# Graph attention and experts on one core: counts read back early, attention's first tiles fetched in the projection, ten weight blocks split in attention

**Trace summary.** How to read it: one execution, slowest core, us unless ns; L and a number is a source line. 1 busy time by engine, 2 the same in 40 slices (tenths; PEclk the granted TensorE clock), 3 DMA queues, 4 the chain that set the end, 5 groups by cost and what they waited for, 6 DMA issues and landing times. The chain is left out here.

```text
span 1712.4 us, 22112 instructions
## 1 busy us (share of the span) xinstructions
PE 1370.9 (80%) x7252; PEld 1213.9 (71%) x7253; DVE 1103.6 (64%) x2075; ACT 469.1 (27%) x836; POOL 198.6 (12%) x297
## 2 busy tenths in 40 slices
PE   2878998756999849999999983999986137878875
PEld 1335665246999849999999983899983125878765
DVE  6777776536999659899899943333324778344542
ACT  2011111131221234554555433322202200333421
POOL 3001001100000000000000003000000400334443
PEclk9557998667999969999999995999995555889997
DMA  7001232175443296522122017612104303255442
GB/s 199 11 19 47 87 92 65 52 191 148 154 133 92 76 228 161 148 75 82 53 75 82 23 45 210 163 56 60 49 9 138 110 2 95 74 193 172 153 147 73
DMA packets 82433, 173.01 MB, mean 101 GB/s; under 512 B 16212, under 2 KB 45136, under 8 KB 80848
## 3 DMA queue, kind: packets, MB, share of 16 engines
q1 hardware_dynamic: 57656, 116.15, 23.5%
q10 hardware_dynamic: 18692, 32.71, 6.9%
q0 software_dynamic: 6000, 23.05, 4.1%
HBM read 128.32 MB, written 49.99 MB: 104 GB/s over the span
## 5 line engine op out<-in xcount | busy, mean ns | idle before, releaser
L1092 PE MATMUL at_acc<-at_h,at_q 125*125 125x193 f32 x2400 | 396.0, 329 | 30.2 <-DVE at_q L1048 18.2
L1092 PEld LDWEIGHTS at_acc<-at_h,at_q 125*125 125x125 f32 x2400 | 395.1, 189 | 31.1 <-issue 18.4
L999 ACT ACTIVATE at_e<-at_e,src_score 125x1250 f32<-125x1250 f32 x120 | 160.6, 1338 | 183.6 <-DVE at_e L1036 183.4
L1036 DVE SCALAR_TENSOR_TENSOR at_e<-at_d_bc,src_score 125x1250 f32<-125x1250 f32 x120 | 181.3, 1513 | 29.4 <-DMA at_d_bc<-dd_dram 29.4
L1048 DVE SCALAR_TENSOR_TENSOR at_q<-at_e,at_cntt 125x1250 f32<-125x1250 f32 x120 | 174.3, 1453 | 6.4 <-DMA at_cntt<-cntt_dram 5.8
L864 DVE CUSTOM_DVE_ANT_0 pj_junk<-as_bc,far 125x1250 bf16<-125x1250 f32 x120 | 166.8, 1454 | 14.9 <-PEq L672 14.9
L395 PE MATMUL ps_c<-b1h,a1h 125*128 x476 | 148.8, 456 | 33.2 <-DVE b1h L579 29.4
L395 PEld LDWEIGHTS ps_c<-b1h,a1h 125*128 x476 | 53.4, 117 | 113.4 <-issue 91.2
L1255 PE MATMUL mx_acc<-mx_w_hi,mx_emb_hi 128*125 128x384 f32 x360 | 95.3, 346 | 3.4 <-DVE mx_emb_lo L1206 2.3
L1137 POOL TENSOR_TENSOR mx_w_lo<-mx_w,mx_w_hi 128x768 fp32r<-128x768 f32 x9 | 19.3, 2145 | 660.7 <-ACT mx_w_hi L1186 660.7
L579 DVE TENSOR_TENSOR b1h<-cols_q,col_t 125x1252 f16 x119 | 95.8, 805 | 0.0
(11 more groups left out here) (295 smaller groups left out, 2353.4 us busy)
## 6 DMA issues: line engine op xcount, KB each, us to landing
ex_w<-in_w_dram SPq DMA_DIRECT2D x16, 1152.0 KB, 6.7
at_d_bc<-dd_dram SPq DMA_DIRECT2D x12, 1093.8 KB
h_dram<-pj_ht ACTq DMA_DIRECT2D x30, 337.8 KB
agg_dram<-at_agg SPq DMA_DIRECT2D x12, 840.0 KB
mx_a_in<-agg_dram ACTq DMA_DIRECT2D x30, 336.0 KB
enc_w<-in_W_dram SPq DMA_DIRECT2D x24, 384.0 KB, 3.0
mx_w<-in_W_out_dram SPq DMA_DIRECT2D x18, 384.0 KB, 3.6
at_h<-h_dram ACTq DMA_DIRECT2D x2, 3377.5 KB
```

What stands on the lines that cost most here:

```text
L999: act.activation(e[:, T % EB, :], e[:, T % EB, :], ACT.Exp, bias=src_score2[:, l, i, h:h + 1]).then_inc(e_made, 1)
L1036: dve.scalar_tensor_tensor(out=e[:, T % EB, :], in0=d_bc[:, n % 2, 0, :], scalar=src_score[:, l, i, h:h + 1], in1=d_bc[:, n % 2, 1, :], op ...
L1092: last = pe.matmul(acc[:, bank(n, b), o * CH:(o + 1) * CH], q[:, T % QB, j * P:(j + 1) * P], h_sb[:, (l * NT + i) * H + h, :], start=(i == ...
```

**Timings so far.**

| What | Value |
|---|---|
| Median time | 1714.42 us |
| The profiled execution's own time | 1714.1 us |
| Span of its profile | 1712.4 us |
| Busy: TensorE, VectorE, ScalarE, GpSimd | 1370.9, 1103.6, 469.1, 198.6 us |
| 355 to 384 us (counts read back and turned): granted TensorE clock, DMA rate | 0.74, 249 GB/s |
| 384 to 399 us (turned counts stored): the same | 0.50, 219 GB/s |
| 399 to 575 us (projection): the same | 0.99, 121 GB/s |
| 620 to 1015 us (attention): the same | 0.99, 90 GB/s |
| 1040 to 1075 us (mixing's weights): the same | 0.68, 207 GB/s |

**Reference program.**

```python
def gat_conv(x, src, dst, W, a_src, a_dst, b):          # N 1250, D 768, H 4, C 192; 40000 edges and loops
    h = (x @ W).reshape(N, H, C)
    as_n = (h * a_src).sum(-1)
    ad_n = (h * a_dst).sum(-1)
    e = leaky_relu(as_n[src] + ad_n[dst], 0.2)
    m = segment_max(e, dst)
    p = exp(e - m[dst])
    s = segment_sum(p, dst)
    alpha = p / (s[dst] + 1e-16)
    return segment_sum(alpha[:, :, None] * h[src], dst).reshape(N, H * C) + b

x1 = relu(layernorm(x) @ W_ah + b_ah)
xs = [relu(gat_conv(x1, src, dst, W[l], a_src[l], a_dst[l], b[l])) for l in range(3)]
x = x + relu(concatenate(xs, axis=1) @ W_out + b_out)   # W_out is 2304 x 768
x = x + ffn(layernorm(x))                               # 8 experts, 2 * 1250 places
```

**Change tried.** Three things are moved. Nine of the ten count tiles are read back inside the counting, once their pieces are stored, into memory that the encoder's turned input held; `turn_counts` reads only the tenth, and its end no longer waits for the store of the turned table: ScalarE waits for it at the head of `project`. In the projection's last layer SyncE fetches the turned counts and the first head's destination scores into the places where attention wants them; `attend` loads `h` of the first layer in five pieces in place of three. From the 77th tile of attention on, every fourth tile ScalarE loads a block of `W_out`, ScalarE and VectorE split it (ten blocks in all), into the memory of the first two layers' `h`, so that the first split waits until TensorE has used tile 79 (counted from 0). `mix` loads and splits the other eight, the low parts all on VectorE, where GpSimd made half of them.

```diff
+        far = nc.alloc_sbuf_tensor_at("far", [P, NT, N], BF16, offset=behind)
+        as_bc = nc.alloc_sbuf_tensor_at("as_bc", [P, 2, N], F32, offset=behind + AS_AT)
+        cntt_out = nc.alloc_sbuf_tensor_at("tc_out", [P, NT, N], U16, offset=behind + CNTT_AT)
...
                     b2, k = i // 2, i % 2
                     sp.wait_ge(bucket_copied, i + 3)
                     sp.dma_start(cnt_dram[i * 128:(i + 1) * 128, :], cnt_sb[:, k, :]).then_inc(stored[k], 16)
+                    for j in COUNTS_AT.get(i, ()):
+                        last = (P * (j + 1) - 1) // BD
+                        sp.wait_ge(acc_full, NBLK * KD)
+                        sp.wait_ge(stored[0], 16 * (last // 2 + 2))
+                        sp.wait_ge(stored[1], 16 * ((last + 1) // 2 + 1))
+                        load_counts(sp, j, cnt, cnt_dram, cnt_in)
...
+        cntt = nc.alloc_sbuf_tensor_at("at_cntt", [P, NT, N], U16, offset=behind + CNTT_AT)
+        d_first = nc.alloc_sbuf_tensor_at("at_d_first", [P, 2, N], F32, offset=behind + CNT_AT)
...
+AS_AT = 25024
+CNTT_AT = 35040
+CNT_AT = 60064
+PIECES = ((0, 1), (1, 4), (4, NT))
+H_PIECES = ((0, 1), (1, 2), (2, 4), (4, 7), (7, NT))
+COUNTS_AT = {28: (0, 1), 29: (2, 3), 30: (4, 5), 31: (6,), 33: (7,), 37: (8,)}
...
+def load_counts(sp, j, cnt, cnt_dram, cnt_in):
+    rows = cnt_dram.rearrange("(d q) w -> d (q w)", q=SQ)
+    for r0, r1 in PARTS:
+        sp.dma_start(cnt[r0:r1, j, :], rows[j * P + r0:j * P + r1, :]).then_inc(cnt_in[j], 16)
...
-                rows = cnt_dram.rearrange("(d q) w -> d (q w)", q=SQ)
-                for j in range(NT):
-                    for r0, r1 in PARTS:
-                        sp.dma_start(cnt[r0:r1, j, :], rows[j * P + r0:j * P + r1, :]).then_inc(cnt_in[j], 16)
+                load_counts(sp, NT - 1, cnt, cnt_dram, cnt_in)
...
-                sp.wait_ge(stored, 3 * PARTED)
...
+    ATTEND_AT = (L - 1) * H + 1
...
+                        if n == ATTEND_AT:
+                            sp.wait_ge(h_full, (L - 1) * NT)
+                            sp.wait_ge(cntt_stored, 3 * PARTED)
+                            sp.wait_ge(rows_stored, 16)
+                            load_d(sp, 0, d_first, dd_dram, d_in[0])
+                            for k, (a, b) in enumerate(PIECES):
+                                for r0, r1 in PARTS:
+                                    sp.dma_start(cntt[r0:r1, a:b, :], cntt_dram[a * P:b * P, :].rearrange("(i p) d -> p i d", p=P)[r0:r1, :, :]
+                                                 ).then_inc(cntt_in[k], 16)
...
+                act.wait_ge(cntt_stored, 3 * PARTED)
...
+KF = 10
...
-    PIECES = ((0, 1), (1, 4), (4, NT))
+    LOAD_AT, SPLIT_AT, LOWER_AT = (tuple(range(a, a + 4 * KF, 4)) for a in (76, 81, 82))
...
+        w_first = nc.alloc_sbuf_tensor_at("mx_w_first", [128, 2, KF, D], F32R, offset=nc.sbuf_base)
+        assert 4 * 2 * KF * D <= 4 * 2 * NT * H * CH
         h_sb = sb("at_h", [P, L * NT * H, CH], F32)
-        cntt = sb("at_cntt", [P, NT, N], U16)
-        d_bc = sb("at_d_bc", [P, 2, 2, N], F32)
+        d_bc = (d_first, sb("at_d_second", [P, 2, N], F32))
+        q = sb("at_q", [P, QB, N], F32)
+        assert nc.sbuf_base <= behind + CNTT_AT
+        held = sb("at_held", [P, behind + CNT_AT + 8 * N - nc.sbuf_base], mybir.dt.uint8)
         e = sb("at_e", [P, EB, N], F32)
-        q = sb("at_q", [P, QB, N], F32)
...
+        wo = sb("at_wo", [128, 2, D], F32)
...
-                load_d(0)
-                for n, (a, b) in enumerate(PIECES):
...
-                                     ).then_inc(cntt_in[n], 16)
+                for n, (a, b) in enumerate(H_PIECES):
                     for r0, r1 in PARTS:
                         sp.dma_start(h_sb[r0:r1, a * H:b * H, :].rearrange("p (i h) c -> p i (h c)", h=H),
                                      h_dram[a * P:b * P, :].rearrange("(i p) f -> p i f", p=P)[r0:r1, :, :]).then_inc(h_first_in[n], 16)
-                load_d(1)
+                load_d(sp, 1, d_bc[1], dd_dram, d_in[1])
...
+                def load_wo(c):
+                    if c >= 2:
+                        act.wait_ge(wo_lo_made, c - 1)
+                    act.dma_start(wo[:, c % 2, :], wo_dram[c * 128:(c + 1) * 128, :]).then_inc(wo_in[c % 2], 16)
+                def split_wo(c):
+                    act.wait_ge(wo_in[c % 2], 16 * (c // 2 + 1))
+                    if c == 0:
+                        act.wait_ge(q_used, 2 * NT * H)
+                    act.activation(w_first[:, 0, c, :], wo[:, c % 2, :], ACT.Copy).then_inc(wo_hi_made, 1)
...
                 for T in range(TILES):
                     exps(T)
+                    if T in LOAD_AT:
+                        load_wo(LOAD_AT.index(T))
+                    if T in SPLIT_AT:
+                        split_wo(SPLIT_AT.index(T))
...
+                def lower_wo(c):
+                    dve.wait_ge(wo_hi_made, c + 1)
+                    dve.tensor_tensor(w_first[:, 1, c, :], wo[:, c % 2, :], f32(w_first[:, 0, c, :]), ALU.subtract).then_inc(wo_lo_made, 1)
...
                     weigh(T)
+                    if T in LOWER_AT:
+                        lower_wo(LOWER_AT.index(T))
...
+        held = sb("mx_held", [128, 2, KF, D], F32R)
...
-        w_hi = sb("mx_w_hi", [128, KM, D], F32R)
-        w_lo = sb("mx_w_lo", [128, KM, D], F32R)
+        w_rest = sb("mx_w_rest", [128, 2, KM - KF, D], F32R)
...
+        def weights(part, c):
+            return w_first[:, part, c, :] if c < KF else w_rest[:, part, c - KF, :]
         with nc.Block() as block:
             @block.sync
             def _(sp):
-                for c in range(KM):
-                    if c >= RING:
-                        sp.wait_ge(w_lo_made[(c - RING) % 2], (c - RING) // 2 + 1)
-                    sp.dma_start(w[:, c % RING, :], w_dram[c * 128:(c + 1) * 128, :]).then_inc(w_loaded[c % RING], 16)
+                for i in range(KM - KF):
+                    if i >= RING:
+                        sp.wait_ge(w_lo_made, i - RING + 1)
+                    sp.dma_start(w[:, i % RING, :], w_dram[(KF + i) * 128:(KF + i + 1) * 128, :]).then_inc(w_loaded[i % RING], 16)
...
-            @block.gpsimd
-            def _(pool):
-                for c in range(1, KM, 2):
-                    w_low(pool, c)
...
-                for c in range(KM):
-                    act.wait_ge(w_loaded[c % RING], 16 * (c // RING + 1))
-                    act.activation(w_hi[:, c, :], w[:, c % RING, :], ACT.Copy).then_inc(w_hi_made, 1)
-                    if c == 5:
+                for i in range(KM - KF):
+                    act.wait_ge(w_loaded[i % RING], 16 * (i // RING + 1))
+                    act.activation(w_rest[:, 0, i, :], w[:, i % RING, :], ACT.Copy).then_inc(w_hi_made, 1)
+                    if i == RING - 1:
                         relu(0)
                         load_a(1)
...
                 dve.wait_ge(consts_in, 16 + PARTED)
-                for c in range(0, KM, 2):
-                    w_low(dve, c)
-                    if c == 8:
+                for i in range(KM - KF):
+                    dve.wait_ge(w_hi_made, i + 1)
+                    dve.tensor_tensor(w_rest[:, 1, i, :], w[:, i % RING, :], f32(w_rest[:, 0, i, :]), ALU.subtract).then_inc(w_lo_made, 1)
+                    if i == RING - 1:
                         split(0)
                 split(1)
...
                     for c in range(KM):
-                        if t == 0:
-                            pe.wait_ge(w_lo_made[c % 2], c // 2 + 1)
-                        for e_part, w_part in ((emb_hi, w_hi), (emb_hi, w_lo), (emb_lo, w_hi)):
+                        if t == 0 and c >= KF:
+                            pe.wait_ge(w_lo_made, c - KF + 1)
+                        for e_part, part in ((emb_hi, 0), (emb_hi, 1), (emb_lo, 0)):
```

More of the change, by code:

```diff
@@ L159, in count_and_encode @@
 def count_and_encode(nc, sem, ident, src, dst, cnt_dram, x_dram, w_dram, b_dram, wg_dram, a_src_dram, a_dst_dram, as_dram,
-                     src_score, src_score2, dst_score, x1_stack):
+                     src_score, src_score2, dst_score, x1_stack, cnt_in):
     RING = 3
@@ L187, in count_and_encode @@
         w_lo = x1_stack.enter_context(nc.sbuf_tensor("enc_w_lo", [128, KD, D], F32R))
+        behind = nc.sbuf_base
+        assert behind % 32 == 0
+        far = nc.alloc_sbuf_tensor_at("far", [P, NT, N], BF16, offset=behind)
+        as_bc = nc.alloc_sbuf_tensor_at("as_bc", [P, 2, N], F32, offset=behind + AS_AT)
+        cntt_out = nc.alloc_sbuf_tensor_at("tc_out", [P, NT, N], U16, offset=behind + CNTT_AT)
+        cnt = nc.alloc_sbuf_tensor_at("tc_cnt", [P, NT, SQ * SW], F32, offset=behind + CNT_AT)
         sb = lambda name, shape, dt: ctx.enter_context(nc.sbuf_tensor(name, shape, dt))
@@ L217, in count_and_encode @@
         r = sb("enc_r", [128, 2, BLK], F32)
+        xt_at = nc.sbuf_base
+        xt_hi = sb("enc_xt_hi", [128, KD, NPAD], F32R)
+        xt_lo = sb("enc_xt_lo", [128, KD, NPAD], F32R)
```

(83 more changed lines are left out.)

9 lines of the change are left out of this document (removed).

**Outcome.** The kernel now needs 3.3% less time.

The changed kernel takes 1656.9 us (median of four, 1655.32 to 1659.66), the kernel before 1714.72 us beside it: a ratio of 0.9665, 95% interval 0.9648 to 0.9682, or 57.8 us off. The execution that was profiled took 1659.66 us, its span is 1657.6 us.

A forecast was written before the change was run, and what follows sets the result against it. Stages are closed blocks, so the path runs through each one's head and tail. Gains of 22 (counts), 20 (attention's start) and 15 us (mixing), less 4 for a stall, take 53 off 1714.4: 1661 us, range 1648 to 1680.

The forecast's parts named there:

- Counts: Turning block: nine count tiles already there, VectorE starts some 4 us earlier, ten tiles at 2 us each; 22 us off.
- Attention's start: Head of attention: TensorE's waits of 18.2 us for its first tile and 12.1 for h become about 10; 20 us off.
- The projection has room for the fetch: Projection: DMA moves only 121 GB/s and VectorE ends before TensorE, so a small delay from the fetch is free.
- Mixing: Head of the mixing: issuing eight weight blocks takes some 20 us, where 18 took 44.24; 15 us off.
- The stall: Attention: the first weight split holds ScalarE until tile 79 is used and holds back TensorE; 4 us added.
- The strongest way to the other side: Projection: the 4.4 MB fetch blocks SyncE's queue, source scores come some 60 us late; 1722 us; slower given 0.02.

**Why the prediction was right, and which terms were mis-sized.**

The forecast was 1661 us (1648 to 1680), by 22 us off in the turning of the counts, 20 off at attention's start, 15 off in the mixing and 4 on for a stall at the first split. Measured were 1656.9 us, 57.8 off instead of 53.

**Main cause.** The kernel is a row of closed blocks, and at the heads of three of them the engines stood waiting for data that DMA could have brought earlier. The change brings them earlier. With the counts read late again the kernel took 16.0 us more, with the turned counts and first scores fetched in attention 19.6 us more, with all 18 weight blocks in the mixing 13.6 us more, and with the store waited for 3.1 us more: 52.3 of the 57.8 us, each difference known to about 4 us. By the lengths of the blocks the same four are 18.4 us (turning), 23.6 (attention), 11.0 (mixing, less what attention gains) and 4.8 us (turning).

**Counts (said: 22 us, DMA queues are the limit, then 2 us a tile, and the store runs on behind).** Right in kind. The block in which the counts are turned fell from 45.0 to 20.0 us: 25.0. The term that was mis-sized is the pace of the turning: TensorE took 13.95 us for ten tiles, 1.4 a tile, and ScalarE's last copy ended 16.1 us after the block's start, not 20. The forecast had no term for what follows: only the landing of the store runs on, its issuing does not. The block now ends on SyncE's last store issue (370.59 to 373.92), not on any compute engine, and the projection starts 3.9 us after the last copy. The Trainium skill, Perfetto Trace Analysis, § What "DMA-bound" means, says that the window profiled on an issuing sequencer is descriptor generation, not data movement; the trace agrees in so far as the data landed later: with the store waited for the projection started 4.8 us later in the block. But the window is not the same for the same transfer: one issue of 13 rows of the store took 13.03 us in the kernel before, behind the count loads, and 0.67 us in the changed kernel.

**Attention's start (said: 30.3 us of waits become about 10, 20 us off).** Right. TensorE waits 10.4 us, so 19.9 are gone, and putting the fetch back, together with the coarser pieces of h, brought them back as 18.1 and 12.0. What of this the finer pieces of h do alone stays open.

**The projection has room for the fetch (said: a small delay is free).** Right. DMA rose to 0.96 of its time and 263 GB/s for 28 us, TensorE lost none of it, VectorE waited once, for 0.4 us, and the projection takes 199.2 us with and without the fetch. The Trainium skill, DMA: Bandwidth & Descriptors, § Issuing engines are not separate DMA queues, says that transfers issued by ScalarE and SyncE run on the same 16 engines and interleave. That fits: ScalarE's stores of h went on beside SyncE's fetch, with its copies still 6.3 us apart. The strongest way to the other side, source scores some 60 us late and 1722 us in all, did not come about; those 0.4 us are all of it.

**Mixing (said: 15 us, as issuing the weight blocks takes 44 us and then some 20).** Right in kind, short by 3, and not by the path that was named. The first result came 13.0 us sooner after the first issue (44.5 for 57.6 us). The issuing of all 18 blocks did not hold it back: before, TensorE ran its first product without a wait from 34.1 to 55.4 us after the first issue, while blocks were issued until 44.2. What moved is the start of that product, from 34.1 to 24.1 us. It hung on the second tile's aggregates (TensorE waited 11.2 and 1.0 us for them, now 4.5) and on VectorE's split of the first tile (2.3 us), which ScalarE and VectorE had queued behind six and nine weight blocks, and now behind three. With all 18 blocks back in the mixing, and that order with them, the product started after 33.4 us and the mixing took 15.2 us more; no run separates the number of blocks from the order. The product itself took 1.2 us less, and the result, which had waited for VectorE, came 1.9 us sooner behind its end. The turning still waits 18.5 us for the first tile's aggregates (18.2 before): this is what is left at the head of the block. The second result followed the first after 21.0 us instead of 25.9, 4.9 us that the forecast had no term for. Before, TensorE waited 4.1 us (1.71, 0.43 and 1.96) for the third tile's aggregates ahead of its second product, and began that at half its pace (0.84 us for two matmuls, later 0.51).

**The stall (said: 4 us, from the first split holding ScalarE).** Right: 3.9 us, and with nine splits in place of ten, each four tiles later, it vanished and attention fell from 412.3 to 408.1 us. The kernel without any split in attention took 408.1 us there too, so the rest of the splits is free.

**Not foreseen.** The experts' block, which the change does not touch, took 4.8 us more in the profiled execution. Other placement of x2 and the scores in the old kernel gave a ratio of 1.0003, so that is not shown to be the reason; it is open, and part of it may be the scatter of that block (434.6 to 438.0 us among changed kernels). The old kernel with that placement took 433.4 us there, 2.6 more than the one before. Without the 4.8 us the profiled span would have fallen by 59.6 us instead of 54.8.

**What to carry to other kernels.**

When stages are closed blocks, look at the head of each one for what the first instruction waits on, and at the block before for idle DMA and for memory that is already dead; the gains of such moves nearly add up here (52.3 of 57.8 us), as they should where each wait lies on the path by itself. Look also at the order in which an engine takes its work at the head: what the first product needs should not stand behind loads that it does not need yet (here the order moved together with the weight blocks, and its own share was not measured). When moved work reuses memory that is freed late, do not queue the wait for it on an engine that also feeds the critical loop: start the moved work a few tiles later, when the wait is already satisfied, and the 3.9 us stall is not paid. After such a move, read again what ends the block: here it is the issuing of a store, and no longer data or arithmetic.

**What the runs showed of the hardware.**

The issue of the turned table's last part, two DMAs of 250 columns of 16 bits, held SyncE for 3.33 us, while the two DMAs of the part before, twice as large, took 0.92 us at 368.12:

```profile
368.12 0.92 SPq L709 DMA_DIRECT2D cntt_dram<-tc_out  x2
```

Between 364 and 374.4 us DMA was at 0.93 of its time and 260 GB/s. The size of the transfer does not decide it: of the 3.33 us the first DMA, 112 rows, took 0.30, and the second, 13 rows, 2.98. The plainest case is the second DMA of the store's first part, the same 13 rows of 500 columns in both kernels; before, it was issued behind the 20 count loads and four of source scores, with DMA busy throughout (a share of 1.03 and 243 GB/s from 369 to 382 us). Before, and then after:

```profile
369.00 13.03 SPq L686 DMA_DIRECT2D cntt_dram<-tc_out  x1
```

```profile
363.55 0.67 SPq L709 DMA_DIRECT2D cntt_dram<-tc_out  x1
```

With the counts read late in the changed kernel it took 12.63 us. So an issue can last longer when earlier transfers are still under way, and it holds all that the engine issues after it; which limit it runs into is not shown.

TensorE turned the tiles at two paces. Before, a tile took about 2.5 us at a granted clock of 0.50 (1.2 GHz; the first tile, and the last three, 377.3 to 385.2 us), and 1.35 us at 0.98 (2.4 GHz; the third to the seventh, 363.7 to 377.2 us). The length of the gaps does not tell the two apart by itself: 1.3 to 1.5 us of waiting stood ahead of the fast tiles four to seven, and 1.5 us ahead of the slow eighth. In the changed kernel's unbroken run the clock was 0.50 in the first 3.1 us and 0.87 in the 10 us from 358 on, and the ten tiles took 1.4 us each on average.
